# A decoder layer's first scores in four products of 32 rows, 1/sum spread by GpSimd, and the values' low halves made by VectorE from PSUM

### What is the reference?

```python
# 1: attention over 64 latent keys, 16 heads of 16, the four largest logits kept
Q = (x @ Wq.T + bq)                                   # heads of HD = 16
logits = einsum('bhtd,lhd->bhtl', Q, latent) / 4
top, idx = top_k(logits, 4); w = softmax(top)
attn = (sum_k w_k * latent[idx_k] + V) @ Wo.T + bo
x = layernorm(x + attn)
# 2: cross attention, 16 heads, over 64 rows of a context per batch
scores = einsum('bhsr,bhlr->bhsl', q_r, k_r); p = softmax(scores)
x = layernorm(x + einsum(p, kv_rope, w_kc_kv) @ Wo.T)
# 3: gated FFN 256 -> 1024 -> 256, activations rounded to 8 bits, ternary weights
x = layernorm(x + linear_bit(silu(linear_bit(x, w1)) * linear_bit(x, w2), w3))
```

### What was edited?

The first scores are made from 32-row slices of Q (two heads each, against a `lat_k` with two head masks in place of four), with each of the four row groups writing to a bank of its own, 256 columns used of 512. PSUM is declared as two tensors of four banks. The first sum gets a small reciprocal on VectorE, and a GpSimd copy spreads it. The low halves of V are PSUM minus the high half, on VectorE; `VL` and the identity's negative are gone. The scaling by 4096 of the second sums' reciprocal goes to GpSimd, the second moments go to ScalarE, and one two-column VectorE operation of `scale_x` becomes two of one column. `WT` reads the turned weights in the new order of heads. All `HOME_...` tables and all engines' lists of calls are ordered anew, and the warm-up products have other counts and places.

```diff
-        wide = [ctx.enter_context(nc.psum_tensor(f"wide{k}", [P, WIDE], F32)) for k in range(4)]
+        wide = [ctx.enter_context(nc.psum_tensor(f"wide{k}", [P, 2 * WIDE], F32)) for k in range(2)]
+
+        def four(table, k):
+            return wide[table[k]][:, :].rearrange("p (r n) -> p r n", r=4)[:, :, 0:L1_COLS]
...
 def L1(n, *freed):
                 for g in range(KD):
-                    for j in range(2):
-                        mm = pe.matmul(pair(HOME_L1, n)[:, j * 512 + g * SEQ:j * 512 + (g + 1) * SEQ],
-                                       QT[b % 2][j * L:(j + 1) * L, g, q * P:(q + 1) * P],
-                                       lat_k[j * L:(j + 1) * L, g, :], start=True, stop=True)
+                    for r in range(4):
+                        rows = slice(32 * r, 32 * (r + 1))
+                        mm = pe.matmul(four(HOME_L1, n)[:, r, g * P:(g + 1) * P],
+                                       QT[b % 2][rows, g, q * P:(q + 1) * P], lat_k[rows, g, :],
+                                       start=True, stop=True)
...
-            def VL(half, b):
...
-                    mm = pe.matmul(pair(HOME_V, 2 * b + half)[:, r * 512:(r + 1) * 512].rearrange(
-                                       "p (c d) -> p c d", c=2), minus_ident16[:], V16[:, b % 2, 0, c:c + 2, :],
-                                   start=False, stop=True, skip_group_check=True)
...
 def copy_L1(n):
-                act.activation(Ls[n % 2][:], pair(HOME_L1, n), ACT.Copy).then_inc(a_L1, 1)
+                act.activation(Ls[n % 2][:].rearrange("p (r n) -> p r n", r=4), four(HOME_L1, n), ACT.Copy).then_inc(a_L1, 1)
...
 def square_2(n):
+                act.wait_ge(a_sq2, n + 1)
+                act.activation(parts2[n], eps_parts[:], ACT.Identity, bias=var2[n], scale=var1[n]).then_inc(a_mom2, 1)
...
 def sum_4(n):
-                dve.reciprocal(r1_spread[n % 2][:].rearrange("p (g j i d) -> p g j i d", g=KD, j=2, i=4),
-                               r1[n % 2][:].rearrange("p (j g i o) -> p g j i o", j=2, g=KD, o=1)
-                               .to_broadcast([P, KD, 2, 4, HD])).then_inc(v_sm1, 1)
+                dve.reciprocal(r1[n % 2][:, 1, :], r1[n % 2][:, 0, :]).then_inc(v_sm1, 1)
...
+            def low_V(half, b):
+
+                dve.wait_ge((a_V0, a_V1)[half], b + 1)
+                high, low = (V16[:, b % 2, w].rearrange("p (r c) n -> p r c n", r=2)[:, :, 2 * half:2 * half + 2]
+                             for w in range(2))
+                dve.tensor_tensor(low, pair(HOME_V, 2 * b + half).rearrange("p (r c n) -> p r c n", r=2, c=2), high,
+                                  ALU.subtract).then_inc((v_VL0, v_VL1)[half], 1)
...
 def sum_2(n):
-                dve.tensor_scalar(r2[n % 2][:, 0, :], r2[n % 2][:, 0, :], 1.0 / P_SCALE, None, ALU.mult
-                                  ).then_inc(v_sc2, 1)
-                dve.wait_ge(v_sc2, n + 1)
...
-                dve.tensor_scalar(parts2[n], eps_parts[:], var1[n], var2[n], ALU.mult, ALU.add).then_inc(v_mom2, 1)
...
+            def spread_1(n):
+
+                pool.wait_ge(v_sm1, n + 1)
+                since(pool, p_RT, n - 1)
+                pool.tensor_copy(r1_spread[n % 2][:].rearrange("p (g r i d) -> p g r i d", g=KD, r=4, i=2),
+                                 r1[n % 2][:, 1, :].rearrange("p (r g i o) -> p g r i o", r=4, g=KD, o=1)
+                                 .to_broadcast([P, KD, 4, 2, HD])).then_inc(g_spr, 1)
...
 def weights_2(n):
+                pool.tensor_scalar(r2[n % 2][:, 0, :], r2[n % 2][:, 1, :], P_SCALE, None, ALU.mult
+                                   ).then_inc(g_sc2, 1)
+                pool.wait_ge(g_sc2, n + 1)
```

More of the change, by code:

```diff
@@ L25 @@
 WIDE = H * L
+L1_COLS = WIDE // 4
 BANK = 512
@@ L41 @@
 Y1_HOMES, Y2_HOMES = 6, 6
-HOME_T1 = (1, 0)
-HOME_T2 = (3,)
+HOME_T1 = (0, 3)
+HOME_T2 = (2,)
 HOME_T2T = (1,)
[L47 to L68, removed]
+HOME_A = (1, 2)
+HOME_C = (1, 3)
+HOME_WF = (0,)
+HOME_WB = (2,)
+HOME_S3 = (3,)
+HOME_Q = (1, 7, 1, 5, 1, 7, 6, 4)
+HOME_L1 = (1, 0, 1, 1, 1, 0, 1, 1, 0, 0, 0, 0, 1, 0, 1, 1)
+HOME_PT1 = (1, 0, 2, 1, 3, 3, 1, 1, 2, 3, 0, 1, 3, 2, 1, 1)
+HOME_WT = (2, 1, 2, 1, 1, 7, 2, 0, 0, 3, 5, 5, 4, 3, 3, 0)
+HOME_O1 = (3, 1, 4, 0, 3, 7, 6, 7, 2, 5, 4, 0, 3, 7, 3, 1)
+HOME_X1T = (0, 6, 2, 3, 4, 3, 6, 4, 2, 5, 1, 5, 3, 5, 3, 5)
+HOME_B = (3, 1, 1, 0, 0, 2, 2, 2, 2, 0, 2, 2, 1, 3, 3, 2)
+HOME_L2 = (3, 2, 0, 1, 2, 2, 3, 1, 0, 3, 1, 0, 0, 3, 2, 3)
+HOME_V = (3, 2, 3, 1, 0, 1, 0, 0, 1, 1, 0, 0, 2, 0, 1, 0)
+HOME_RT = (7, 2, 0, 1, 0, 2, 6, 0, 5, 7, 6, 0, 1, 6, 2, 4)
+HOME_S4 = (7,)
+HOME_O2 = (0, 2, 6, 1, 4, 6, 4, 7, 7, 0, 3, 6, 2, 4, 2, 4)
+HOME_XQT = (6, 5, 5, 5)
+HOME_Z1 = (3, 2, 2, 1, 3, 0, 2, 2, 0, 2, 0, 3, 2, 1, 1, 2)
+HOME_Z2 = (1, 0, 0, 3, 3, 0, 3, 0, 2, 1, 3, 2, 0, 0, 3, 0)
+HOME_HT = (4, 5, 2, 7)
+HOME_O3 = (4, 4, 4, 0, 2, 2, 2, 6, 1, 6, 7, 0, 2, 5, 7, 2)
 def decoder_layer(nc, a, out):
@@ L168, in decoder_layer @@
         d4 = [sb(f"d4_{k}", [P, H, TOPK]) for k in range(2)]
-        r1 = [sb(f"r1_{k}", [P, H]) for k in range(2)]
+        r1 = [sb(f"r1_{k}", [P, 2, H]) for k in range(2)]
         r1_spread = [sb(f"r1_spread_{k}", [P, D]) for k in range(2)]
@@ L342, in _, with bank_of @@
         def _(pe):
-            def bank_of(sem=None, count=0, sem_2=None, count_2=0):
-                if sem is not None:
+            def bank_of(*freed):
+                for sem, count in zip(freed[0::2], freed[1::2]):
                     pe.wait_ge(sem, count)
-                if sem_2 is not None:
-                    pe.wait_ge(sem_2, count_2)
             warmed = [0]
@@ L357, in warm @@
                 for _ in range(count):
-                    mm = pe.matmul(wide[j // 2][:, j % 2 * BANK:(j % 2 + 1) * BANK], zeros[:, 0:P], zeros[:],
+                    mm = pe.matmul(wide[j // 4][:, j % 4 * BANK:(j % 4 + 1) * BANK], zeros[:, 0:P], zeros[:],
                                    start=True, stop=True)
@@ L608, in O2 @@
                 if n % 2 == 0:
-                    pe.wait_ge(a_VL0, b + 1)
-                    pe.wait_ge(a_VL1, b + 1)
+                    pe.wait_ge(v_VL0, b + 1)
+                    pe.wait_ge(v_VL1, b + 1)
                 pe.wait_ge(t_P[n % 2], 16 * (n // 2 + 1))
@@ L674, in _ @@
[L674 to L678, removed]
@@ new lines, in _ @@
+            L1(1, a_T1, 1, p_warm, 2); T2_(); Q(1); PT1(0, a_L1, 2, v_mask, 2); L1(2, a_T2k, 1, a_Q, 2)
+            T2T(a_PT1, 1); PT1(1); A_(0, a_T2, 1); L1(3, a_L1, 3, v_mask, 3); WF(a_PT1, 2); C_(0, a_A, 1)
+            Q(2); RT(0, a_L1, 4, v_mask, 4); A_(1); RT(1, a_C, 1); XW(0); C_(1, a_R, 1); WT(0, a_R, 2)
+            PT1(2, a_A, 2); WB(v_AT, 1); O1(0); B_(0, 0, a_C, 2); B_(1, 0, v_WB, 1, v_y1, 1)
+            WT(1, a_Q, 3); L1(4, a_PT1, 3, a_B, 1); RT(2); B_(2, 0, a_B, 2); XW(1, v_AT, 2)
@@ new lines, in _ @@
+            X1T(0, a_R, 3); O1(1); WT(2, a_B, 3); B_(3, 0, a_X1, 1, v_y1, 2); PT1(3, v_AT, 3)
+            S4(a_L1, 5, v_mask, 5); X1T(1); XW(2); L1(5, a_B, 4, a_PT1, 4); O1(2)
+            L2(0, a_X1, 2, c_sqk, 1); L2(1, v_y1, 3); V_(0, 0, v_sub2, 1); RT(3, a_L1, 6, v_mask, 6)
+            S3(); X1T(2); WT(3, a_R, 4); XW(3); V_(1, 0, v_sub2, 2); O1(3); V_(0, 1, v_VL0, 1)
+            X1T(3, c_mean, 2); RT(4); Q(3, v_VL1, 1); PT1(4, v_VL0, 2); V_(1, 1, a_X1, 4)
+            L1(6, a_Q, 4, a_PT1, 5); L2(2, a_R, 5); L2(3, v_VL1, 2); O2(0, v_sub2, 3)
@@ new lines, in _ @@
+            PT1(5, a_L1, 7, v_mask, 7); WT(4); RT(5, v_sub2, 4); B_(0, 1, v_y2, 1, v_AT, 5); XW(4)
+            L1(7, a_PT1, 6); Q(4, a_B, 5); O2(1, a_R, 6); O1(4); B_(1, 1, a_L1, 8, v_mask, 8)
+            V_(0, 2, a_Q, 5); WT(5); B_(2, 1, a_B, 6); XW(5, v_AT, 6); RT(6); PT1(6, v_y2, 2, v_y1, 5)
+            X1T(4, a_B, 7); O1(5); L1(8, v_VL0, 3, a_PT1, 7); B_(3, 1, a_X1, 5); O2(2, a_R, 7)
+            L2(4, a_B, 8); WT(6, a_L1, 9, v_mask, 9); RT(7); X1T(5); Z_(0, 0, v_y2, 3); O2(3)
+            Z_(1, 0, v_AT, 7, a_X1, 6); XW(6, v_g1, 1); O1(6); PT1(7, v_g2, 1); Z_(0, 1, v_sub2, 5); Q(5)
@@ new lines, in _ @@
+            L1(9, a_R, 8, v_y2, 4, a_PT1, 8); L2(5, v_g1, 2); Q(6, v_y1, 7)
+            V_(1, 2, a_L1, 10, v_mask, 10); WT(7); X1T(6, a_Q, 7); Z_(1, 1, v_AT, 8); PT1(8, v_sub2, 6)
+            XW(7, a_Q, 6); V_(0, 3, v_g2, 2); O1(7); O2(4, a_PT1, 9); L1(10, v_VL0, 4)
+            L2(6, a_X1, 7, v_y1, 8); X1T(7, v_y2, 5); Z_(0, 2, a_X1, 8); Z_(1, 2, a_L1, 11, v_mask, 11)
+            L2(7); B_(0, 2, v_g1, 3); B_(1, 2, v_g2, 3); PT1(9, v_sub2, 7); RT(8, a_B, 9)
+            L1(11, a_B, 10, v_sub2, 8); O2(5, a_PT1, 10); Q(7); WT(8, a_L1, 12, v_mask, 12); Z_(0, 3)
@@ new lines, in _ @@
+            RT(11, a_L1, 14, v_mask, 14); V_(1, 4); Z_(0, 5, a_R, 12); XW(10, v_y2, 7); WT(11, v_AT, 11)
+            O1(10); PT1(12, v_sub2, 10); Z_(1, 5, v_g1, 6); O3(2, v_y1, 11); O2(7, a_PT1, 13)
+            XW(11, v_g2, 6); X1T(10); O1(11); L1(14, v_y3, 3, v_y2, 8); RT(12, a_X1, 11); O3(3, v_y1, 12)
+            L2(10, v_VL1, 5); V_(0, 5, v_y3, 4, a_R, 13); PT1(13, a_L1, 15, v_mask, 15); O2(8)
```

(102 more changed lines are left out.)

312 lines of the change are left out of this document (99 added, 213 removed).

### What does the profiler show before the change?

One profiled execution on the slowest core, in us unless ns is written; L12 is line 12 of the kernel. 1 busy time (PEld: TensorE's weight loads), 2 busy tenths in 40 slices (PEclk: granted clock), 3 DMA queues, 4 the chain that ended last, 5 costly groups with the idle time before them and its releaser, 6 DMA issues.

```text
span 353.3 us, 6899 instructions
## 1 busy us (share of the span) xinstructions
PE 319.8 (91%) x2272; PEld 202.6 (57%) x2272; DVE 297.2 (84%) x705; ACT 291.4 (82%) x495; POOL 252.1 (71%) x251
## 2 busy tenths in 40 slices
PE   8988899999897999998999998999999998977582
PEld 4676586647363675555775555557754754444341
DVE  2547731999997999999999999998999999899951
ACT  2567578997887587777879898997999999999995
POOL 4260720779989978988467995986889986997541
PEclk9999999999999899999999999999999999999987
DMA  7999800001220014132203323073223364443011
GB/s 249 249 432 422 350 6 2 0 1 32 47 44 0 3 27 95 30 61 45 61 17 73 63 61 75 17 108 88 45 62 65 77 114 104 89 89 77 4 45 45
DMA packets 58291, 30.66 MB, mean 87 GB/s; under 512 B 53584, under 2 KB 56144, under 8 KB 57168
## 3 DMA queue, kind: packets, MB, share of 16 engines
q1 hardware_dynamic: 58256, 30.22, 32.9%
HBM read 15.01 MB, written 2.10 MB: 48 GB/s over the span
## 4 chain that ended last, share of the span: by engine, by line
PE 35%; DVE 23%; issue 17%; POOL 14%; ACT 8%; DMA 1%; SPq 0%; DVEq 0%; POOLq 0%; ACTq 0%
PE wide L560 4%; PE wide L616 4%; PE wide L641 3%; PE wide L572 3%; PE wide L479 3%; DVE m L1130 2%; DVE r L1187 2%; PE wide L358 2%; POOL Ls L1395 2%; DVE m L1172 2%; PE wide L528 2%; PE wide L491 2%; DVE tiny L1223 2%; POOL P L1435 2%; DVE region_c L1237 2%
## 5 line engine op out<-in xcount | busy, mean ns | idle before, releaser
L572 PE MATMUL wide<-B_sb,x1T 128*128 128x512 f32 x128 | 58.4, 599 | 1.5 <-ACT V L900 1.3
L1130 DVE MAX8 m<-Ls 128x8 f32<-128x64 f32 x256 | 33.8, 211 | 17.3 <-ACT Ls L824 17.3
L616 PE MATMUL wide<-V,PT 128*128 128x256 f16 x384 | 44.6, 273 | 0.0
L1395 POOL TENSOR_TENSOR Ls<-Ls,m 128x1024 f32<-128x1024 f32 x16 | 30.9, 1933 | 18.6 <-DVE m L1130 18.5
L1402 POOL TENSOR_TENSOR Ls<-Ls,masks 128x1024 f32<-128x1024 f32 x16 | 34.1, 2133 | 13.8 <-ACT Ls L834 11.4
L1427 POOL TENSOR_TENSOR P<-P,r 128x1024 f32<-128x1024 f32 x16 | 30.4, 1903 | 18.4 <-DVE r L1192 18.0
L616 PEld LDWEIGHTS wide<-V,PT 128*128 128x128 f16 x384 | 37.3, 98 | 7.6 <-issue 1.6
L572 PEld LDWEIGHTS wide<-B_sb,x1T 128*128 128x128 f32 x128 | 23.4, 190 | 29.5 <-issue 26.5
L641 PE MATMUL wide<-tern,region_k 128*128 128x512 f16 x128 | 33.1, 385 | 3.9 <-ACT region_k L933 1.7
L1435 POOL TENSOR_TENSOR P<-P 128x1024 f16<-128x1024 f32 x16 | 34.1, 2134 | 0.9 <-ACT P L885 0.8
L1139 DVE RECIPROCAL r_spread<-r 128x256 f32<-128x256 f32 x16 | 28.0, 1753 | 0.6
(11 more groups left out here) (203 smaller groups left out, 875.8 us busy)
## 6 DMA issues: line engine op xcount, KB each, us to landing
region_q<-in_wqx SPq DMA_DIRECT2D x1, 2048.0 KB, 18.7
region_c<-in_woTx SPq DMA_DIRECT2D x1, 2048.0 KB, 10.9
out_x<-region_q SPq DMA_DIRECT2D x16, 128.0 KB, 1.9
region_c<-in_wkcqT SPq DMA_DIRECT2D x2, 768.0 KB, 12.8
region_r<-in_t1w SPq DMA_DIRECT2D x1, 1024.0 KB, 9.1
region_r<-in_w1T SPq DMA_DIRECT2D x1, 1024.0 KB, 13.8
region_t<-in_w2T SPq DMA_DIRECT2D x1, 1024.0 KB, 15.7
w_raw<-in_w3T SPq DMA_DIRECT2D x1, 1024.0 KB, 17.7
```

What stands on the lines that cost most here:

```text
L572: mm = pe.matmul(pair(HOME_L2, n)[:, r * 512:(r + 1) * 512], x1T[n % 2][:, k, :], B_sb[:, n // 2 % 2, k, r * 512:(r + 1) * 512], start=(k ...
L616: mm = pe.matmul(bank(HOME_O2, n)[:, 0:D], PT16[n % 2][:, u * PAIRS + c, :], V16[:, b % 2, w, c, :], start=(u == w == c == 0), stop=(u == ...
L1130: ins = dve.max(m8[n % 2][:, h, :], Ls[n % 2][:, h * L:(h + 1) * L])
L1395: pool.tensor_tensor(heads(Ls[n % 2][:]), heads(Ls[n % 2][:]), over_heads(m8[n % 2][:, :, 0:1]), ALU.subtract).then_inc(g_d1, 1)
```

### How long did it take before?

| what | value |
|---|---|
| median of 3 runs | 355.45 us |
| the profiled execution: its own time, its span | 355.07 us, 353.3 us |
| busy: PE / DVE / ACT / POOL | 319.8 / 297.2 / 291.4 / 252.1 us |
| last chain: PE, DVE, issue, POOL, ACT | 35%, 23%, 17%, 14%, 8% |
| L1189 DVE scaling of the second sums, 128x16 | x16, 6.7 us busy, mean 418 ns |
| L1192 DVE reciprocal of the second sums, 128x16 | x16, 4.0 us, 253 ns |
| L1209 DVE moments, 128x3 | x16, 8.5 us, 533 ns |
| L479 PE eight products of `L1(n)`, run on the timeline at 154.03 us | 1.14 us |
| L599 PE two products of `VL`, run on the timeline at 155.59 us | 0.59 us, 0.43 us to the next run |

### Faster or slower?

New time over old: 0.9505, so faster.

The changed kernel takes 338.98 us (median of 3 runs, 338.37 to 339.63) against 355.45 us before; the ratio is 0.9505, 95% interval [0.9407, 0.9604]. That lies inside the range, 4 us under the predicted 343 us.

The account below looks back on a forecast made before the run. No single wait sets the pace; TensorE and VectorE are both nearly full, so a gain must come off both. With idle time unchanged, 355.4 - 17 (TensorE) = 338 us; 5 us given back makes 343 us, range 335 to 353.

Parts of the forecast that it names:

- subtracting products: TensorE's products for the low halves of V: 32 at some 0.21 us dropped, so 7 us less on TensorE.
- TensorE as the path that sets the end: Whole span: TensorE's path gets 17 us shorter, taken off 355.4 us with idle time unchanged, giving 338 us.
- VectorE's relief: VectorE over the whole span: work removed less the low halves taken on, net about 20 us less.
- The four terms of the forecast: VectorE: wide reciprocal 28.0 us becomes 4.0, second-sum scaling (6.7) and moments (8.5) go, low halves add 19.5 us.
- the mis-sized term: First scores on TensorE: 1.14 us per tile becomes an estimated 0.5 us with four row groups, 10 us less.
- The 5 us given back: TensorE waiting at times for a free PSUM half, and 1/sum's extra hop over GpSimd: 5 us added to 338 us.
- sixteen small activations: ScalarE: new small activations add about 4 us, against 16.1 us that ScalarE loses.
- The way to 363 us: Bank hold serializes scores with B, V and gate products, over 1.5 us per tile; slower by over 2% had chance 0.09.

### Why the time was forecast rightly and the reason only in part

**The main cause.** The gain of 16.5 us is removed work turned into time by call lists and PSUM homes laid out for it. In the kernels that ran, neither did it alone. Four combinations show it, old or new work in the old or new order. Old work in the old order took 355.45 us, new work in the new order 338.98 us. All the new work but the new first scores, in the old order, took 356.49 us, beside 356.52 us for the kernel before on the same chip. The old work in the new order took 374.53 us, beside 357.55 us for the kernel before. For one and the same work (all the new parts, but the first scores still by 64 rows) the new order and homes were worth 12.8 us: 343.69 us against 356.49 us. In both mixed kernels the moved calls stand where a trace had their inputs ready, and no better places were searched. A kernel in the old order with work only taken away and no call moved bears on that: it left out the subtracting products and made the wide reciprocal a small one and a copy, so that TensorE had 6.6 us and VectorE 5.5 us less to do, and the time fell by 2.8 us (1.2 to 4.5 us).

**TensorE as the path that sets the end: near in size, wrong as a mechanism.** The forecast took TensorE's shorter work, 17 us, off the total with its idle time as it was, and gave 5 us back for new waits. In the end TensorE lost 13.6 us of busy time and the span 16.1 us. But the idle time is not a constant that work is taken off. It was 33.5 us before, 31.0 us after, and 40.3 us when the new work ran in the old order, so that less work gave the same end. The forecast gave the new order of the lists no term of its own. The runs showed it to be a condition of the gain. That the idle time came out almost as before, so that the sum fitted, is in this respect luck.

**VectorE's relief: right in size (20 us forecast, 19.5 us measured), and it counted for more than was said.** The four terms of the forecast came out as measured (wide reciprocal 24.0 us less, scaling 6.7 us less, moments 8.5 us less, low halves 19.3 us more). The forecast gave nothing to the split of a two-column operation in two, which took 5.0 us more off VectorE; three products that prepare the context took 4.3 us more (6.4 against 2.1 us), and the two nearly cancel. With the wide reciprocal alone put back in the new order the kernel took 350.32 us, 11.3 us more, without one more product on TensorE. The forecast said that a gain has to come off both engines, and then summed TensorE alone.

**The first scores: the mis-sized term.** TensorE's time for them was forecast to fall from 1.14 to 0.5 us per tile, 10 us in all. Counted from start to next start on the timeline they went from 1.06 to 0.66 us, 6.4 us in all. The 1.14 us was the run with its modelled end, which overlaps the next run, and half the columns came with twice the instructions. With the scores alone put back as they were the kernel took 343.69 us, 4.7 us more, a size that the noise leaves uncertain. The subtracting products were sized rightly: 7 us forecast, 6.9 us by the timeline.

**The 5 us given back did not come.** The first scores hold four of eight PSUM banks from the product until the mask is made, and 1/sum takes one more hop over GpSimd; together these were to cost 5 us. The hold was about as long as forecast (some 6 us; at the tile whose scores start at 211.35 us the mask ends at 217.2 us), but in the changed kernel's trace no wait of TensorE ended with VectorE's mask. TensorE's idle time fell by 2.5 us instead. The wait of the spread for VectorE's reciprocal, 6.8 us in all, lay on GpSimd, which is idle 74 us in all. With the gain in TensorE's work 3.4 us smaller than forecast (17 against 13.6) and the 5 us not given back, the two errors went against each other: 343 us, plus 3.4, less 5 and less 2.5, is 339 us.

**ScalarE and GpSimd: right in their totals.** ScalarE was forecast 12 us less and lost 11.7 us, though its sixteen small activations took 6.2 us and not 4. GpSimd was forecast 13 us more and got 11.0 us: a spread took 0.40 us where 0.6 us was forecast, a scaling 0.33 us where 0.25 us was. The way to 363 us, scores held up behind the products of B, V and the gate, did not occur. As a sum it did not fit its own words either: 1.5 us for each of 16 tiles on top of 338 us gives 362 us, but 1.5 us "more than is saved" would come on top of 355.4 us and give 379 us.

**What stays open.** How much of the order's 12.8 us is the lists, how much the PSUM homes and how much the places of the warm-up products wasn't tried. Whether the old lists with better places for the moved calls would show part of the gain wasn't tried either. In the new order, the wide reciprocal put back alone cost 11.3 us, the scores by 64 rows 4.7 us, and the low halves by TensorE and ScalarE 13.4 us. They add up to 29.4 us, 13 us more than the whole gain. So they can't be read as the parts' shares of the gain. It would fit if each also held what a list costs that isn't laid out for it; that is argued and not shown.

### What carries over to other kernels?

In a kernel of in-order lists with four engines at 70 to 91%, don't count on removed work as a gain unless the lists are laid out anew for it: in the old lists, with the moved calls put in by hand, it gave nothing here. Before forecasting, ask whether the change brings a new order with it, and test a part by putting it back in both orders. Read the cost of a group of short overlapping products from start to next start, not from its mean or from the length of its run.

### What did the runs show of the hardware that was not expected?

A spread of 16 values to 256 columns took GpSimd 0.396 us as a mean. The same copy on VectorE took 0.29 us or up to 2.0 us. The timeline of VectorE in the kernel that made it there:

```profile
39.34 1.97 DVE L1128 COPY r_spread<-r 128x256 f32<-128x256 f32 x1
...
45.76 0.29 DVE L1128 COPY r_spread<-r 128x256 f32<-128x256 f32 x1
...
68.64 2.01 DVE L1128 COPY r_spread<-r 128x256 f32<-128x256 f32 x1
```

And of GpSimd in the same kernel:

```profile
39.23 1.93 POOL L1384 TENSOR_TENSOR Ls<-Ls,m 128x1024 f32<-128x1024 f32 x1
...
68.57 1.94 POOL L1384 TENSOR_TENSOR Ls<-Ls,m 128x1024 f32<-128x1024 f32 x1
```

Both long copies began about 0.1 us after a GpSimd operation of 1.93 us and ended some 0.15 us after its end (41.31 against 41.16 us, 70.65 against 70.51 us); the copy at 45.76 us ran beside none and took 0.29 us. All nine copies that took over 1 us began during a GpSimd operation on 1024 columns, and none of the seven short ones did. The Trainium skill, "SBUF — State Buffer", section "SBUF: two separate sides", calls the port pair that the two engines share an exclusive lock and not a split of bandwidth: of a GpSimd operation and a VectorE one in a mode with two ports, whichever starts first has it for the whole instruction. The trace agrees with it for the nine long copies. It does not agree for every GpSimd operation: one short copy ran wholly within a GpSimd power of 3 columns and was not held up, GpSimd's row first.

```profile
246.90 0.86 POOL L1406 TENSOR_TENSOR tiny<-tiny,three_roots 128x3 f32<-128x3 f32 x1 [0.98 <-DVE tiny L1198]
...
247.26 0.29 DVE L1128 COPY r_spread<-r 128x256 f32<-128x256 f32 x1
```

A spread on GpSimd took 0.40 us each time, on VectorE 1.06 us as a mean.
